# Middle and low parts of the convolution's messages on GpSimd instead of VectorE

### Which function is being tuned?

```python
# B, N, F, H, D = 8, 3000, 64, 4, 16
# layer 0: attention, masked by adj
scores = einsum('hbnd,hbdm->hbnm', f_self, f_other)
masked = where(adj * scores >= 0, adj * scores, 0.2 * adj * scores) / sqrt(16)
masked += where(adj == 0, -1e9, 0)
attn = softmax(masked, -1) * (adj != 0)
x = layernorm(x + relu(einsum('bhnm,bhmo->bhno', attn, feats) + bias))
# layer 1: three graph convolutions
def graph_conv(X, A, Wm, Ws, b):
    M = einsum('bnc,oc->bno', X, Wm)          # the messages
    return matmul(A, M) + einsum('bnc,oc->bno', X, Ws) + b
h = relu(graph_conv(x, adj, Wm0, Ws0, b0))
h = relu(graph_conv(h, adj, Wm1, Ws1, b1))
x = layernorm(x + graph_conv(h, adj, Wm2, Ws2, b2))
```

### Which lines change?

GpSimd gets a `split_messages` of its own with the copy that makes the middle part and the subtraction that makes the low part, and a `convolutions` that goes through the slots in order, so that splits and masks come in the order of the slots. VectorE keeps the subtraction of the high part from PSUM.

```diff
@@ vector: split_messages(b, l, j)
                 n = b * (LAYERS * GROUPS) + l * GROUPS + j + 1
-                high, mid, low = (M3[:, l % 2, GROUP * j:GROUP * j + GROUP, a, :] for a in range(3))
+                high = M3[:, l % 2, GROUP * j:GROUP * j + GROUP, 0, :]
                 left = REST.rearrange("p (t f) -> p t f", f=F)
                 if n > 1:
                     dve.wait_ge(m3_done, n - 1)
                 dve.wait_ge(m3_high, n)
                 v.tensor_tensor(left, pM[0:P, :].rearrange("p (t f) -> p t f", f=F), high, ALU.subtract
                                 ).then_inc(m3_rest, 1)
-                dve.wait_ge(m3_rest, n)
-                v.tensor_copy(mid, left).then_inc(m3_mid, 1)
-                dve.wait_ge(m3_mid, n)
-                v.tensor_tensor(low, left, mid, ALU.subtract).then_inc(m3_done, 1)
@@ gpsimd
+            def split_messages(b, l, j):
+
+                n = b * (LAYERS * GROUPS) + l * GROUPS + j + 1
+                mid, low = (M3[:, l % 2, GROUP * j:GROUP * j + GROUP, a, :] for a in (1, 2))
+                left = REST.rearrange("p (t f) -> p t f", f=F)
+                pool.wait_ge(m3_rest, n)
+                apart(pool)
+                g.tensor_copy(mid, left).then_inc(m3_mid, 1)
+                pool.wait_ge(m3_mid, n)
+                g.tensor_tensor(low, left, mid, ALU.subtract).then_inc(m3_done, 1)
+
+            def convolutions(b):
+
+                split_messages(b, 0, 0)
+                for l in range(LAYERS):
+                    for j in range(GROUPS):
+                        for s in range(SLOTS):
+                            if l == 0 and j == 0 and s in (2, 36):
+                                split_messages(b, 0, 1 if s == 2 else 2)
+                            if j >= 1 and s == 10 and l + 1 < LAYERS:
+                                split_messages(b, l + 1, j - 1)
+                            if j == 0 and l >= 1 and s == 10:
+                                split_messages(b, l, GROUPS - 1)
+                            if b + 1 < B:
+                                for n in units_g((l * GROUPS + j) * SLOTS + s):
+                                    step_a(b + 1, n)
+
@@ gpsimd, the batches
             for b in range(B):
                 for s in range(DRAIN):
                     step(b, s)
-                if b + 1 < B:
-                    for n in range(AHEAD):
-                        step_a(b + 1, n)
+                convolutions(b)
```

### What did one profiled run look like?

One profiled execution on the slowest core, in us unless ns is written; L12 is line 12 of the kernel. 1 busy time (PEld: TensorE's weight loads), 2 busy tenths in 40 slices (PEclk: granted clock), 3 DMA queues, 4 the chain that ended last, 5 costly groups with the idle time before them and its releaser, 6 DMA issues.

```text
span 6719.6 us, 98908 instructions
## 1 busy us (share of the span) xinstructions
PE 6393.7 (95%) x35760; PEld 2495.3 (37%) x35760; DVE 5963.5 (89%) x10517; ACT 2767.0 (41%) x5206; POOL 1958.4 (29%) x1879
## 2 busy tenths in 40 slices
PE   6899999999999999999999999999999999999998
PEld 2233343333433334333343334433344333433334
DVE  7999889997899988999889997899978999789981
ACT  0166502665036640466304662056620666116660
POOL 2233312332123321333213331133311333123320
PEclk9999999999999999999999999999999999999999
DMA  5443433434234343343424344344443444434320
GB/s 125 111 107 105 111 82 104 107 102 108 81 107 109 99 105 84 107 110 102 102 81 110 107 110 93 84 110 110 110 90 84 113 107 111 87 91 110 102 55 6
DMA packets 278020, 661.87 MB, mean 98 GB/s; under 512 B 90330, under 2 KB 129946, under 8 KB 277018
## 3 DMA queue, kind: packets, MB, share of 16 engines
q1 hardware_dynamic: 277530, 655.55, 38.1%
HBM read 630.81 MB, written 24.58 MB: 98 GB/s over the span
## 4 chain that ended last, share of the span: by engine, by line
DVE 49%; PE 45%; issue 4%; ACT 2%; SPq 0%; DMA 0%; POOL 0%; DVEq 0%; ACTq 0%; POOLq 0%
DVE pB L735 15%; PE pB L641 14%; DVE misc L695 11%; DVE pA L735 8%; PE pO L536 6%; PE pA L466 5%; DVE pA L685 4%; PE pB L466 4%; PE pB L510 3%; PE pB L524 3%; DVE pB L685 3%; PE misc L476 2%; DVE cm L695 2%; PE pA L524 2%; PE pA L510 2%
## 5 line engine op out<-in xcount | busy, mean ns | idle before, releaser
L975 ACT ACTIVATE E<-pB 125x500 f32<-125x500 f32 x3072 | 1632.3, 587 | 915.9 <-PE pB L524 890.1
L735 DVE SCALAR_TENSOR_TENSOR pB<-pB,MT 125x1000 f32<-125x1000 f32 x1536 | 1883.6, 1229 | 77.8 <-PE pB L510 76.5
L641 PE MATMUL pB<-AT,M3S 125*64 125x500 fp8e4 x10368 | 1252.0, 380 | 37.7 <-DVE M3S L888 37.6
L1116 POOL TENSOR_SCALAR MT<-AT 125x1000 bf16<-125x1000 f32 x576 | 591.8, 1027 | 2291.3 <-issue 2110.0
L695 DVE CUSTOM_DVE_ANT_0 misc<-misc,M 125x500 f32<-125x500 f32 x1728 | 1168.3, 676 | 65.4 <-PE misc L476 65.2
L536 PE MATMUL pO<-E,VA 125*17 125x500 f32 x9216 | 1195.4, 591 | 4.1 <-ACT E L975 4.0
L1106 POOL TENSOR_SCALAR M<-A 125x1000 bf16<-125x1000 f32 x576 | 601.9, 1045 | 2015.4 <-DVE cm L685 1363.9
L685 DVE CUSTOM_DVE_ANT_0 pA<-pA,M 125x1000 f32<-125x1000 f32 x720 | 869.2, 1207 | 280.2 <-PE pA L466 259.4
L975 ACT ACTIVATE E<-pA 125x500 f32<-125x500 f32 x1536 | 818.9, 586 | 534.1 <-PE pA L524 526.8
L524 PE MATMUL pB<-FQ,FO 98*125 98x500 bf16 x3072 | 970.9, 398 | 27.3 <-DVE pB L735 27.0
L735 DVE SCALAR_TENSOR_TENSOR pA<-pA,MT 125x1000 f32<-125x1000 f32 x768 | 944.9, 1230 | 44.9 <-PE pA L510 42.8
(11 more groups left out here) (88 smaller groups left out, 3741.8 us busy)
## 6 DMA issues: line engine op xcount, KB each, us to landing
A<-in_adj SPq DMA_DIRECT2D x576, 437.5 KB
AT<-in_adj_turned SPq DMA_DIRECT2D x576, 437.5 KB
A<-in_adj SPq DMA_DIRECT2D x576, 50.8 KB
AT<-in_adj_turned SPq DMA_DIRECT2D x576, 50.8 KB
scratch<-M3S SPq DMA_DIRECT2D x48, 375.0 KB, 4.2
FS<-scratch SPq DMA_DIRECT2D x288, 62.5 KB, 3.3
FO<-scratch SPq DMA_DIRECT2D x48, 375.0 KB, 12.3
E<-in_x_turned SPq DMA_DIRECT2D x8, 750.0 KB, 22.9
```

The costliest lines, as they stand in the source:

```text
L641: last = mm(bank[F * h:F * h + F, 0:C], M3[:, l % 2, t, a, :], AT[:, tile, N // 2 * h + C * j:N // 2 * h + C * j + C].bitcast(FP8), start= ...
L735: v.scalar_tensor_tensor(out=pu, in0=pu, scalar=0.0, op0=ALU.max, in1=MT[:, e % RING, s // PAIRS % 2, :].unsqueeze(1).broadcast_to([P, 2, C]),
L975: nc.scalar.activation(E[0:P, s % 4, C * a:C * a + C], bank_b(s)[0:P, a, 0:C], ACT.Exp, scale=0.2).then_inc(exp_done, 1)
L1116: g.tensor_scalar(MT[:, e % RING, :, :], AT32[:, e % 2, :, :], -1.0, BIG, ALU.add, ALU.mult).then_inc(mt_ready, 1)
```

### What were the times without the change?

| what | before |
|---|---|
| median of the timed runs | 6724.3 us |
| the profiled execution: its time / its span | 6721.35 us / 6719.6 us |
| PE busy | 6393.7 us (95%) |
| DVE (VectorE) busy | 5963.5 us (89%) |
| ACT (ScalarE) busy | 2767.0 us (41%) |
| POOL (GpSimd) busy | 1958.4 us (29%) |
| the stretch 900 to 1000 us, inside a convolution stage: PE / DVE / POOL busy | 96.86 / 86.54 / 18.97 us |
| mean granted clock of TensorE | 0.988 of full |

### What happened to the run time?

Run time stayed within half a per cent, down by 0.33%.

The changed kernel takes 6700.23 us (median of six runs, 6697.89 to 6704.33) beside 6724.37 us for the kernel before (6722.86 to 6725.99): 24 us less, a ratio of 0.9967 with a 95% interval of 0.9957 to 0.9976.

What follows compares the result with a forecast made beforehand. The prediction took TensorE to set the convolution stage's pace, with VectorE following with the maxima that free score banks. It summed 6724.3 - 24 (gain) + 8 (cost) = 6708 us, range 6697 to 6722.

Steps and rivals of the forecast that it cites:

- TensorE stands still mainly around the splits, and that loss should vanish: Convolution stage: TensorE loses 0.6 to 0.7 us per split; this should vanish with 1.12 us taken off VectorE.
- Six splits in each of seven batches carry the gain: Six splits per stage lie beside maxima with TensorE this tight; seven batches have a next batch.
- The gain, 6 splits x 7 batches x 0.6 us, counted as 24 us: Splits beside the next batch's maxima: TensorE's lost time vanishes, about 25 us, of which 24 us was counted.
- The cost, 0.9 us more at the first split of each batch, 8 times, 7 us in all: TensorE waits for each batch's first split: GpSimd's operations 0.61 us longer, hand-overs 0.25 us; 7 us over 8 times.
- The 0.25 us that the prediction estimated for the hand-overs: At each batch's first split: hand-over from VectorE to GpSimd and between GpSimd's two operations, 0.25 us.
- In the last batch the third split becomes a wait too, 1 us: Last batch, without score units between: TensorE also waits for the third split, costing 1 us.
- The ways to the other side, both with 6732 us: At splits, PSUM subtraction causes the idling, or GpSimd slows the maxima: only cost left; slower by over 0.2%, chance 0.08.

### Why was the prediction right in its mechanism and low in both of its terms?

The main cause of the measured 24 us: VectorE no longer spends 1.12 us of each split between a batch's PSUM subtraction and the maxima that TensorE waits for. With an equal 1.11 us of other work put back at that place on VectorE, in the eight splits behind the first of each batch, and nothing else changed but the semaphore waits that order it, the kernel took 6730.2 us. That is 10 us more than the kernel before timed beside it (6720.5), where the changed one has 24 us less. The gain is larger than the result shows, because part of it is paid at the first split of every batch: with that split alone left to VectorE the kernel took 6685.7 us, 37 us under the kernel before.

The prediction took 24 us off and added 8. One profiled execution of each kernel gives 34 us off and 12 on, and 5 us more elsewhere, 17 us less in all in this pair. Both terms were too low, and the two errors partly cancel in the sum; that part is luck.

**TensorE stands still mainly around the splits, and that loss should vanish: right.** Around two splits of the first stage TensorE was busy for 6.41 and 6.30 of 7.00 us before, and for 7.00 and 7.00 after. Before, the maxima waited for the whole split:

```profile
859.06 0.14 DVE L685 DVE_READ_ACCUMULATOR2_ANT cm<- 125x1 f32 x1
859.39 0.69 DVE L883 TENSOR_TENSOR OT<-pO,M3S 125x512 f32<-125x512 f32 x1 [0.19 <-ACT M3S L1022]
860.12 0.43 DVE L886 CAST M3S<-OT 125x512 bf16<-125x512 f32 x1
860.58 0.69 DVE L888 TENSOR_TENSOR M3S<-OT,M3S 125x512 bf16<-125x512 f32 x1
861.19 1.20 DVE L685 CUSTOM_DVE_ANT_0 pA<-pA,M 125x1000 f32<-125x1000 f32 x1
```

After, VectorE even has to wait for the next scores (0.36 us) behind its subtraction:

```profile
864.17 0.69 DVE L883 TENSOR_TENSOR OT<-pO,M3S 125x512 f32<-125x512 f32 x1 [0.19 <-ACT M3S L1018]
865.22 1.21 DVE L685 CUSTOM_DVE_ANT_0 pA<-pA,M 125x1000 f32<-125x1000 f32 x1 [0.36 <-PE pA L466]
```

**Six splits in each of seven batches carry the gain: right.** With only the six splits of the second and third layer moved, the kernel took 6686.8 us, within 1.1 us of the time with all but the first one moved (6685.7).

**The gain, 6 splits x 7 batches x 0.6 us, counted as 24 us: the larger of the two mis-sized terms.** From slot 24 of a convolution stage (a slot is a pair of its matmuls) to the first transpose back of its result, the stages became 4.1 or 4.2 us shorter in three batches, 0.68 us a split, 3.5 us in one and 6.2 to 6.4 us in three; the last batch gained nothing, and over all eight it was 34.1 us. Two things are in it. At 0.68 us a split the product is 29 us, not 24: the prediction rounded 0.6 to 0.7 us down and then took a bit off again. The rest, about 5 us net, is TensorE's clock: three stages were 2.2 us longer than the others in the kernel before, and in exactly these three the granted clock shows 0.83 over 10 us where it shows 1.00 at the same place in the others. In the changed kernel its mean over this stretch is 1.00 in every batch. The prediction had no term for such drops. They also came with VectorE's work put back: in two batches with 1.11 us of row maxima, in all seven with the copy and subtraction that contend with GpSimd. What brings one in a given batch stays open.

**The cost, 0.9 us more at the first split of each batch, 8 times, 7 us in all: right in sign, too low.** With the first split alone moved, TensorE's way from the first transpose of the nodes to slot 24 grew by 11.9 us over eight batches. The wait itself grew by 1.06 us (4.69 to 5.75) and not by 0.9, as GpSimd's copy took 0.84 us there and not 0.61: VectorE's node scaling, an operation with two SBUF inputs, began 0.05 us ahead of it. The 0.25 us that the prediction estimated for the hand-overs without naming rows was near: they took 0.17 and 0.09 us.

```profile
816.91 0.68 DVE L883 TENSOR_TENSOR OT<-pO,M3S 125x512 f32<-125x512 f32 x1
...
817.71 0.42 DVE L863 TENSOR_TENSOR X<-H,rstd 125x256 f32<-125x256 f32 x1
817.76 0.84 POOL L1169 CAST M3S<-OT 125x512 bf16<-125x512 f32 x1 [21.44 <-DVE OT L883]
818.69 1.15 POOL L1171 TENSOR_TENSOR M3S<-OT,M3S 125x512 bf16<-125x512 f32 x1
...
819.98 0.63 PE L641 MATMUL pB<-AT,M3S 125*64 125x500 fp8e4 x2 [5.75 <-POOL M3S L1171]
```

Over eight batches the wait makes 8.5 us of the 11.9. The rest goes with TensorE's clock behind the wait. Here the first batch from the end of the wait to slot 24, before and then after (the granted clock is the third number from the end):

```profile
816.20:825.90 9.70, 9.70 (x59) 4.91 (x59) 2.21 (x4) 0.58 (x1) 0.00 (x0) 0.76 1.04 135
```

```profile
819.98:830.60 10.62, 10.62 (x58) 5.15 (x58) 0.69 (x1) 0.58 (x1) 2.79 (x3) 0.68 1.04 146
```

TensorE is busy all the way in both and does the same matmuls, in 9.70 us at a mean clock of 0.76 and in 10.62 us at 0.68. Over eight batches this way took 78.5 us before, 82.0 in the changed kernel and 81.9 with the first split alone moved. It varies within a kernel too: the kernel before has batches of 9.2 us at 0.80 and of 10.6 us at 0.69. The clock moves between 2.4 and 1.2 GHz, and after the longer wait more of the matmuls ran at the lower level on average. The Trainium skill, "TensorE: Matmul & The Clock Gate", section "What's actually happening", names these two levels and ties them to how busy TensorE has been lately; the trace agrees. A kernel that kept TensorE busy through the wait was not tried, so the 3.4 us is argued from rows, not shown by a run.

**In the last batch the third split becomes a wait too, 1 us: right.** TensorE's ninth wait for a split appeared there, 0.9 us.

**The ways to the other side, both with 6732 us.** That TensorE's idle time came from the PSUM subtraction and not from the 1.12 us is refuted by the trial with 1.11 us put back. That GpSimd would slow the maxima is refuted too: their longest took 1.243 us before and 1.244 after. But the mechanism behind that fear is real. With VectorE's 1.1 us put back as three plain copies beside GpSimd, the kernel took 6819.0 us, and a copy of 256 columns took 1.13 us. In the changed kernel VectorE's remaining operations at that place, the subtraction from PSUM (0.69 us) and the maxima (1.21 and 1.24 us), kept their length; each reads one of its inputs from PSUM.

### What carries over to other kernels?

In this kernel the engines' total times said little: what counts is how long a helper job stands ahead of the instruction that the busiest engine waits for, and how often; move it away there, and leave it on the faster engine where the bottleneck waits for the job itself. When work goes to GpSimd, look at what VectorE does in the same microsecond: here copies within SBUF and operations with two SBUF inputs held up GpSimd's and were held up by them, while row maxima and operations with an input in PSUM were not. And a cause is best tested by putting the removed time back with an operation that doesn't contend, its length read in the trace before the verdict.

### What did the runs show of the hardware?

- VectorE and GpSimd took turns by whole instructions. VectorE's copy of 256 columns SBUF to SBUF took 1.13 us, ending 0.15 us after GpSimd's subtraction; a second copy of 512 columns took 0.71 us where the first took 0.43; a subtraction of two SBUF inputs took 0.98 us and not 0.69. The Trainium skill, "SBUF — State Buffer", section "Who interferes with whom", says that the pair of ports shared by the two engines is an exclusive lock held for a whole instruction, and that whoever issues first gets it. The trace agrees, with a small overlap: GpSimd's copy, VectorE's second copy and GpSimd's subtraction each ended 0.13 to 0.15 us sooner after the other's end than their own length (0.61, 0.43 and 1.15 us) would have it.
- Row maxima of fp32 data in SBUF (0.69 and 0.42 us) kept their length in the same place, as did the maxima on PSUM (1.21 and 1.24 us). The same section of the Trainium skill's "SBUF — State Buffer" counts copies in a 2-port mode and operations with two SBUF inputs among those that conflict with GpSimd, and says that a `tensor_reduce` on trn2 never does. The trace agrees.
- With TensorE's wait 1.06 us longer, the way to slot 24 grew by 0.8 to 2.1 us, by 1.5 on average. After it seven of eight batches were alike (18.4 to 18.9 us, the last 17.3), where before the batches spread from 16.4 to 17.8 us.
- A short drop of the granted clock inside the stretch behind slot 24 (0.83 over 10 us) went with 2.1 to 2.3 us more: 221.7 to 221.9 us in three batches of the kernel before against 219.6 or 219.7 in four.
